# A Fourier gate on a real transform: gate weights inside the turning matmul, real inverse, inner products of channel pairs in space, tanh for sigmoid

### What was edited?

The stage computes the same with other intermediate results.

- **Transform.** `dft` holds the cosine and cosine + sine, two blocks instead of three. The real part of the transform is needed for the gate alone; the gated signal goes forward and back through cosine + sine, a real transform that is its own inverse up to the factor N. The gate is the same at a frequency and at its opposite, so the result is the real inverse; one absolute value replaces squares, sum and root.
- **Gate weights.** `cgw` is the moving side of the matmul that turns `feat` (`ps[2]`, `cgT`), so the channels are already mixed when the cosine transform is applied.
- **Inner products.** By Parseval's relation the norms and products of a head's rows are taken over the places, times N: two Squares with a running sum on ScalarE and one reduction on VectorE. The imaginary softmax has equal inputs and gives one half each; the imaginary mix is half the sum of `feat` and `fp`.
- **Sigmoid** is (1 + tanh(x/2))/2: the halves of `cg2_w` and `cg2_b` are made at L1525, the 1 is added in the gating instruction, the last half is in the scale of the absolute value.
- **Order.** The turns of `x1C` stand behind the convolution and ahead of everything else. A Gelu on a column of parameters stands ahead of ScalarE's wait for the convolution. VectorE evacuates `T` earlier, and `featT` and `gT` in ScalarE's place. The gate branch is turned and added apart from the attention branch. Fillers: 3 becomes 1 ahead of the convolution, 4 becomes 1 + 1 + 2 in the stage, 7 behind it stays.

Left out below: widths (`dft`, two of `co` and `co + si`, `gated`, `gT`), the place of `cgT` and the names of the semaphore counts (`FFT_MM`, `TURNED`, `TO_T`).

```
@@ -735,7 +736,7 @@
...
-            keep_busy(3, bank=6)
+            keep_busy(1, bank=6)
...
@@ -745,44 +746,49 @@
                               skip_group_check=True)
             last.then_inc(S["conv_mm"], 1)
-            pe.wait_ge(S["feat"], 1)
-            for t in range(PT):
-                last = tr(ps[2][:, t * P:t * P + P], feat[:, t * P:t * P + P], ident)
-            last.then_inc(S["fft_mm"], 1)
-            pe.wait_ge(S["late_in"], LATE)
-            mm(ps[5][:, 0:N], cst_("swap"), feat, start=True, stop=True).then_inc(S["swap_mm"], 1)
-            pe.wait_ge(S["fft_ev"], FFT_EV["featT"])
-            for t in range(PT):
-                last = mm(ps[3], featT[:, t, :], dft[:, t, 0:2 * N], start=(t == 0), stop=(t == PT - 1))
-            last.then_inc(S["fft_mm"], 1)
-            pe.wait_ge(S["fft_ev"], FFT_EV["f2"])
-            pe.wait_ge(S["pool_bd"], 6)
-            mm(ps[6][:, 0:N], cgw, F2[:, 0:N], start=True, stop=True).then_inc(S["fft_mm"], 1)
-            mm(ps[4], cst_("swap"), F2, start=True, stop=True).then_inc(S["swap_mm"], 1)
             pe.wait_ge(S["x1_ready"], 2 * BG)
             for g in range(BG):
                 for t in range(PT):
-                    last = tr(ps[0][:, (t * BG + g) * P:(t * BG + g + 1) * P],
+                    last = tr(ps[4][:, (t * BG + g) * P:(t * BG + g + 1) * P],
                               x1C[:, g * N + t * P:g * N + t * P + P], ident)
             last.then_inc(S["toT_mm"], 1)
-            keep_busy(4)
-            pe.wait_ge(S["gated"], 2)
-            for a in range(2):
-                for t in range(PT):
-                    last = tr(ps[7][:, (a * PT + t) * P:(a * PT + t + 1) * P],
-                              gated[:, a * N + t * P:a * N + t * P + P], ident)
+            pe.wait_ge(S["feat"], 1)
+            pe.wait_ge(S["pool_bd"], 6)
+            for t in range(PT):
+                last = mm(ps[2][:, t * P:t * P + P], feat[:, t * P:t * P + P], cgw, start=True, stop=True)
             last.then_inc(S["fft_mm"], 1)
-            pe.wait_ge(S["fft_ev"], FFT_EV["gT"])
-            for n, (a, t) in enumerate(((0, 0), (0, 1), (1, 0), (1, 1))):
-                last = mm(ps[2], gT[:, a, t, :], dft[:, t, a * N:a * N + 2 * N], start=(n == 0), stop=(n == 3))
+            for t in range(PT):
+                last = tr(ps[3][:, t * P:t * P + P], feat[:, t * P:t * P + P], ident)
             last.then_inc(S["fft_mm"], 1)
+            mm(ps[5][:, 0:N], cst_("swap"), feat, start=True, stop=True).then_inc(S["swap_mm"], 1)
+            mm(ps[7][:, 0:N], cst_("swap"), feat, start=True, stop=True).then_inc(S["swap_mm"], 1)
+            pe.wait_ge(S["cgT_ev"], 1)
+            for t in range(PT):
+                last = mm(ps[6][:, 0:N], cgT[:, t, :], dft[:, t, 0:N], start=(t == 0), stop=(t == PT - 1))
+            last.then_inc(S["fft_mm"], 1)
+            pe.wait_ge(S["turned"], TURNED["featT"])
+            for t in range(PT):
+                last = mm(ps[1][:, 0:N], featT[:, t, :], dft[:, t, N:2 * N], start=(t == 0), stop=(t == PT - 1))
+            last.then_inc(S["fft_mm"], 1)
+            keep_busy(1, bank=0)
+            pe.wait_ge(S["gated"], 1)
+            for t in range(PT):
+                last = tr(ps[3][:, t * P:t * P + P], gated[:, t * P:t * P + P], ident)
+            last.then_inc(S["fft_mm"], 1)
+            pe.wait_ge(S["turned"], TURNED["gT"])
+            for t in range(PT):
+                last = mm(ps[2][:, 0:N], gT[:, t, :], dft[:, t, N:2 * N], start=(t == 0), stop=(t == PT - 1))
+            last.then_inc(S["fft_mm"], 1)
+            keep_busy(1)
+            pe.wait_ge(S["abs"], 1)
+            for t in range(PT):
+                last = tr(ps[0][:, t * P:t * P + P], gatef[:, t * P:t * P + P], ident)
+            last.then_inc(S["toT_mm"], 1)
+            keep_busy(2)
             pe.wait_ge(S["abs"], 2)
-            for n, src in enumerate((outf, gatef)):
-                for t in range(PT):
-                    last = tr(ps[1][:, (n * PT + t) * P:(n * PT + t + 1) * P], src[:, t * P:t * P + P], ident)
+            for t in range(PT):
+                last = tr(ps[6][:, t * P:t * P + P], outf[:, t * P:t * P + P], ident)
             last.then_inc(S["toT_mm"], 1)
@@ -1220,29 +1226,28 @@
                 else:
                     squares(item)
+            af(small[:, 40:41], par_("gate_b"), ACT.Gelu).then_inc(S["act_own"], 1)
             act.wait_ge(S["bn_ready"], 1)
             act.wait_ge(S["conv_mm"], 1)
             af(feat, ps[0][:, 0:N], ACT.Gelu, bias=small[:, 13:14], scale=small[:, 12:13]).then_inc(S["feat"], 1)
-            act.wait_ge(S["fft_mm"], FFT_MM["featT"])
-            af(featT.rearrange("p t n -> p (t n)"), ps[2][:, 0:PT * P], ACT.Copy).then_inc(S["fft_ev"], 1)
-            act.wait_ge(S["fft_mm"], FFT_MM["f2"])
-            af(F2, ps[3], ACT.Copy).then_inc(S["fft_ev"], 1)
+            act.wait_ge(S["fft_mm"], FFT_MM["cgT"])
+            af(cgT.rearrange("p t n -> p (t n)"), ps[2][:, 0:PT * P], ACT.Copy).then_inc(S["cgT_ev"], 1)
+            act.wait_ge(S["feat"], 1)
+            af(scr[:, 0:N], feat, ACT.Square, accum_out=small[:, 16:17]).then_inc(S["norms"], 1)
+            act.wait_ge(S["swap_mm"], 2)
+            af(scr[:, N:2 * N], ps[7][:, 0:N], ACT.Square, accum_out=small[:, 17:18]).then_inc(S["norms"], 1)
             act.wait_ge(S["fft_mm"], FFT_MM["cg"])
-            own.link(af(cg, ps[6][:, 0:N], ACT.Gelu, bias=small[:, 15:16], scale=small[:, 14:15]))
-            af(cg, cg, ACT.Sigmoid, bias=par_("cg2_b"), scale=par_("cg2_w")).then_inc(S["cg_act"], 1)
-            act.wait_ge(S["l2_sum"], 1)
-            af(small[:, 18:20], small[:, 16:18], ACT.Sqrt).then_inc(S["l2_std"], 1)
-            act.wait_ge(S["fft_mm"], FFT_MM["gT"])
-            af(gT.rearrange("p a t n -> p (a t n)"), ps[7], ACT.Copy).then_inc(S["fft_ev"], 1)
+            af(cg, ps[6][:, 0:N], ACT.Gelu, bias=small[:, 15:16], scale=small[:, 14:15]).then_inc(S["cg_act"], 1)
+            act.wait_ge(S["cg_act"], 1)
+            af(cg, cg, ACT.Tanh, bias=small[:, 1:2], scale=small[:, 0:1]).then_inc(S["cg_act"], 1)
+            act.wait_ge(S["l2"], 1)
+            af(small[:, 18:20], small[:, 18:20], ACT.Sqrt).then_inc(S["l2"], 1)
             act.wait_ge(S["sm2_in"], 1)
-            af(small[:, 28:32], small[:, 28:32], ACT.Exp).then_inc(S["sm2_exp"], 1)
+            af(small[:, 28:30], small[:, 28:30], ACT.Exp).then_inc(S["sm2_exp"], 1)
+            act.wait_ge(S["fft_mm"], FFT_MM["inv"])
+            af(gatef, ps[2][:, 0:N], ACT.Abs, scale=0.5 / N).then_inc(S["abs"], 1)
             act.wait_ge(S["sum_sq"], 1)
             af(outf, outf, ACT.Sqrt).then_inc(S["abs"], 1)
-            act.wait_ge(S["fft_mm"], FFT_MM["inv"])
-            af(gated, ps[2], ACT.Square).then_inc(S["inv_sq"], 1)
-            act.wait_ge(S["sum_sq"], 2)
-            af(gatef, gatef, ACT.Sqrt, scale=1.0 / (N * N)).then_inc(S["abs"], 1)
             ln_std(1)
@@ -1523,6 +1528,8 @@
...
+            link(ts_(small[:, 0:1], par_("cg2_w"), 0.5, None, ALU.mult))
+            link(ts_(small[:, 1:2], par_("cg2_b"), 0.5, None, ALU.mult))
...
@@ -1531,6 +1538,7 @@
...
+            link(ts_(small[:, 22:23], par_("tau"), float(N), None, ALU.mult))
...
@@ -1543,52 +1551,49 @@
                 v_.tensor_copy(image(x1C[:, g * N:g * N + N]), xp[:, g, 3:19, 3:19]).then_inc(S["x1_ready"], 1)
-            Fp, fp = ps[4], ps[5][:, 0:N]
-            dve.wait_ge(S["fft_ev"], FFT_EV["f2"])
-            sm = small
-            link(v_.tensor_tensor_reduce(scr, F2, F2, 1.0, 0.0, ALU.mult, ALU.add, sm[:, 16:17]))
-            dve.wait_ge(S["swap_mm"], 2)
-            link(v_.tensor_copy(mixed, Fp))
-            link(v_.tensor_tensor_reduce(scr, mixed, mixed, 1.0, 0.0, ALU.mult, ALU.add, sm[:, 17:18]))
+            sm, fp = small, ps[5][:, 0:N]
+            dve.wait_ge(S["toT_mm"], TO_T["x1"])
+            link(v_.tensor_copy(T, ps[4]))
+            dve.wait_ge(S["fft_mm"], FFT_MM["featT"])
+            v_.tensor_copy(featT.rearrange("p t n -> p (t n)"), ps[3][:, 0:PT * P]).then_inc(S["turned"], 1)
+            dve.wait_ge(S["feat"], 1)
+            dve.wait_ge(S["swap_mm"], 1)
+            link(v_.tensor_tensor_reduce(mixed[:, 0:N], feat, fp, 1.0, 0.0, ALU.mult, ALU.add, sm[:, 21:22]))
+            imag = mixed[:, N:2 * N]
+            link(tt_(imag, feat, fp, ALU.add))
+            link(stt(imag, imag, 0.25, imag, ALU.mult, ALU.mult))
+            dve.wait_ge(S["norms"], 2)
+            ts_(sm[:, 18:20], sm[:, 16:18], float(N), 1e-6, ALU.mult, ALU.add).then_inc(S["l2"], 1)
             link(v_.tensor_copy(sm[:, 20:21], sm[:, 16:17]))
-            link(v_.tensor_tensor_reduce(scr, F2, mixed, 1.0, 0.0, ALU.mult, ALU.add, sm[:, 21:22]))
-            link(v_.tensor_tensor_reduce(scr[:, 0:N], F2[:, N:2 * N], mixed[:, 0:N], 1.0, 0.0, ALU.mult, ALU.add,
-                                         sm[:, 22:23]))
```

(74 more changed lines are left out.)

### What did one profiled run look like?

One profiled execution on the slowest core, in us unless ns is written; L12 is line 12 of the kernel. 1 busy time (PEld: TensorE's weight loads), 2 busy tenths in 40 slices (PEclk: granted clock), 3 DMA queues, 4 the chain that ended last, 5 costly groups with the idle time before them and its releaser, 6 DMA issues.

```text
span 349.6 us, 5850 instructions
## 1 busy us (share of the span) xinstructions
PE 291.1 (83%) x1958; PEld 169.0 (48%) x1958; DVE 166.3 (48%) x431; ACT 147.4 (42%) x328; POOL 54.0 (15%) x61
## 2 busy tenths in 40 slices
PE   6989999996858899898999779777976887678873
PEld 2333333453423589888983355675432542225421
DVE  3243336610675757886756455212603573125830
ACT  1267677703723563645632420211123594144940
POOL 3114836510000600033000002222000000000001
PEclk9889999999989999999999956999999999879999
DMA  3964200000000000000000000000010000000000
GB/s 97 229 119 100 71 3 1 2 2 0 2 0 0 1 2 0 2 2 0 0 2 0 0 2 0 0 0 3 0 19 18 0 0 0 17 17 0 0 0 30
DMA packets 4193, 6.47 MB, mean 18 GB/s; under 512 B 1318, under 2 KB 3750, under 8 KB 3885
## 3 DMA queue, kind: packets, MB, share of 16 engines
q1 hardware_dynamic: 3910, 5.84, 7.4%
q10 hardware_dynamic: 264, 0.37, 0.3%
HBM read 5.95 MB, written 0.26 MB: 18 GB/s over the span
## 4 chain that ended last, share of the span: by engine, by line
PE 27%; DVE 12%; issue 8%; ACT 4%; DMA 4%; POOL 2%; SPq 2%; DVEq 1%; POOLq 0%
DMA recB<-rec_b 4%; PE ps L516 3%; PE ps L1012 2%; PE ps L883 2%; ACT arena L1378 2%; PE ps L877 2%; DVE rmax L1840 2%; PE ps L1124 2%; POOL arena L475 1%; PE ps L1004 1%; PE ps L1102 1%; PE ps L923 1%; SPq L377 1%; PE ps L894 1%; PE ps L1131 1%
## 5 line engine op out<-in xcount | busy, mean ns | idle before, releaser
L516 PE MATMUL ps<-xC,cstb 128*128 128x512 f32 x106 | 52.1, 639 | 0.0
L516 PEld LDWEIGHTS ps<-xC,cstb 128*128 128x128 f32 x106 | 20.9, 206 | 27.2 <-issue 27.1
L631 PE MATMUL ps<-arena,cstb 32*128 32x512 f32 x128 | 22.4, 657 | 0.6 <-ACT arena L1183 0.6
L1203 ACT ACTIVATE bds<-ps 128x512 f32<-128x512 f32 x32 | 17.2, 598 | 7.4 <-PE ps L631 6.2
L485 POOL TENSOR_TENSOR arena<-w32b,cstb 128x1024 f32<-128x1024 f32 x4 | 7.6, 1895 | 63.8 <-PEq L998 49.8
L648 PE MATMUL ps<-bds,arena 128*32 128x256 f32 x160 | 17.4, 384 | 0.0
L494 POOL TENSOR_TENSOR ln_a<-tC,hC 128x512 f32<-128x512 f32 x1 | 1.3, 1267 | 104.3 <-DVE hC L1875 104.3
L1378 ACT ACTIVATE arena<-ps,rmax 128x256 f32<-128x256 f32 x32 | 14.9, 471 | 5.2 <-DVE rmax L1840 5.2
L877 PE MATMUL ps<-arena 128*128 128x160 f32 x96 | 15.3, 307 | 2.0 <-issue 1.2
L877 PEld LDWEIGHTS ps<-arena 128*128 128x128 f32 x96 | 13.4, 190 | 3.0 <-DVE arena L1703 1.6
L1395 ACT ACTIVATE arena<-ps,w2c 128x512 f32<-128x512 f32 x16 | 9.7, 688 | 11.3 <-PE ps L1124 11.3
(11 more groups left out here) (420 smaller groups left out, 609.1 us busy)
## 6 DMA issues: line engine op xcount, KB each, us to landing
toepb<-toep SPq DMA_DIRECT2D x1, 1536.0 KB
w32b<-w SPq DMA_DIRECT2D x1, 1225.0 KB
cstb<-cst SPq DMA_DIRECT2D x1, 1092.0 KB
recA<-rec_a SPq DMA_DIRECT2D x4, 128.5 KB
w1b<-moe_w SPq DMA_DIRECT2D x1, 264.0 KB
xC<-x SPq DMA_DIRECT2D x1, 256.0 KB, 2.9
w2b<-moe_w SPq DMA_DIRECT2D x1, 256.0 KB
out<-ln_a SPq DMA_DIRECT2D x1, 256.0 KB, 2.2
```

Of the source, the lines that this page charges most:

```text
L516: mm(ps[bank], ident if lhs is None else lhs, xC if rhs is None else rhs, start=True, stop=True)
L631: last = mm(bank_of(item, j), spread[rows, half, :], hats[1 + 4 * kg + bi][rows, :], start=True, stop=True)
L1203: af(home(item, j), bank_of(item, j), ACT.Square).then_inc(S["bank_act"], 1)
```

### How long did it take before?

| what | value |
|---|---|
| median of 3 runs | 355.12 us (353.54 to 357.1) |
| the profiled execution, its own time | 351.63 us |
| its span, first to last instruction | 349.6 us |
| instructions | 5850 |
| TensorE, matmuls | 291.1 us busy, 83% |
| TensorE, weight loads | 169.0 us, 48% |
| VectorE | 166.3 us, 48% |
| ScalarE | 147.4 us, 42% |
| GpSimd | 54.0 us, 15% |
| mean granted TensorE clock | 0.954 of full |

### What was predicted before the run?

No engine fills the stage; one chain passing from engine to engine bounds it. Gains of 9.95 on the chain, 1.72 ahead of the convolution and 0.71 behind total 12.4, from median 355.12 to 342.7 us; 8 in 10: 339.5 to 347.

### Did it help?

The edit saved 3.5% of the run time.

| what | before | after |
|---|---|---|
| median | 354.33 us (4 runs) | 341.25 us (339.61 to 342.39, 4 runs) |
| ratio, with 95% interval | | 0.9647 [0.9591, 0.9702] |
| the profiled execution, its time and span | 351.63, 349.6 us | 342.19, 340.2 us |
| mean granted TensorE clock | 0.954 | 0.948 |
| stage, first filler of L516/L517 to first turn of ln_b | 74.28 to 109.47: 35.19 us | 75.27 to 98.18: 22.91 us |

The changed kernel is 3.5% faster. A ratio and its interval leave disturbed, slower executions out, and a median does not. Its stage is 12.28 us shorter, and its span only 9.4. I read the stage first, then the rest of the span.

A forecast was written before the change was run, and what follows sets the result against it.

The forecast's parts named there:

- Ahead of the convolution: Fillers ahead of the convolution, 3 to 1: four records fewer, the whole 1.72 us counts; VectorE's small products cost 0.
- The cover: Ahead of the convolution: xp is ready 0.10 us before the convolution would start, so it hides none of the gain.
- The load for feat: ScalarE behind the convolution: a dummy Gelu loads the table in idle time, so feat reaches TensorE 1.30 us earlier.
- TensorE's queue: From feat to the gate's Gelu: queued matmuls sum to 2.43 us and set the limit; Gelu starts at E + 3.43.
- Gelu to Exp: ScalarE's Gelu, Tanh, Sqrt, Exp: no load before Tanh; Sqrt done at E + 6.13, Exp at E + 7.64.
- rival A: Tanh needs a table load, 1.30 us on the chain: 344.0; if Square needs one too, 346.6. Chance 0.17.
- Mixing and the end: Behind Exp: outf at E + 10.20, Sqrt done at 10.66, the LayerNorm's first instruction at E + 11.66.
- The gate's side: Gate branch up to its addition: not last, cover over 1 us at each step but Abs.
- The clock: Behind the stage: keep_busy(7) stops delaying ln_b's transposes, 0.71 us, if the clock holds; longest TensorE pause about 0.5.
- Rival B: Clock falls in the new stage or right behind it: gain 8 to 10 us, 345 to 347. Chance 0.10.
- D: Stage gains as forecast, but clock falls behind it take half or more: 349 to 353 us. Chance 0.06.
- C: Slower: with fewer fillers the clock stays at 1.2 GHz from 75 us on, 2.7 slower, 358 us. Chance 0.02.

The follow-up runs named there:

- the first experiment: Kernel before with only keep_busy(3) cut to keep_busy(1) ahead of the convolution and a Gelu ahead of ScalarE's wait: stage 31.99 us, 347.36 us.
- the filled kernel before: Kernel before with four more filler matmuls behind the inverse, in TensorE's 3.59 us pause: stage 36.91 us, 1.72 longer; 360.64 us.

### Why was the prediction right?

The forecast was 342.7 us, and 341.25 came. The stage gained 12.28 of the 12.4 forecast, and that is where the forecast can be tested; that the median comes closer to it than the profiled execution (342.19 where about 339.2 was forecast) is luck of the executions.

**Ahead of the convolution** 1.72 was forecast and 1.71 came. The cover was thinner than I had said: of the 0.10 between `xp` and the convolution the hand-over takes 0.07, and in the kernel after the wait for `xp` ends last. The term came out whole because filler and `xp` end within some hundredths of each other; by these rows one filler fewer would have gained next to nothing. The two small products ahead of VectorE's copy took 0.15 and 0.16 and cost nothing: TensorE was busy without a pause from 54 to 78 us. In the first experiment the term is there again, 1.06 where it was 2.77.

**The load for feat**, 1.30, is shown twice: hidden in the kernel before it gave 1.24, and put back on the chain of the kernel after it cost 1.28. The Trainium skill (ScalarE: Activation LUTs, What ACT_TABLE_LOAD costs) counts 2.66 us for a switch of sets; the trace disagrees, for one load more on the chain made the stage 1.28 and 1.30 longer.

**TensorE's queue**, which I had called the weakest step, put the gate's Gelu at E + 3.43, and it stands at E + 3.41. Part of that is luck: the matmuls in the queue took 2.50, not 2.43, and the hand-over to Gelu 0.20, not 0.31. The two Squares fit in front, with 0.39 to spare. The gate's weights in the turn are worth 0.88 of it, shown by undoing them. That the queue was the limit is shown by the kernel without the second swap, where Gelu comes at E + 3.08. A 256-column swap streams 0.43, and 0.34 of it came back in the stage, because from there on the copy of `cgT` holds up the weight load.

**Gelu to Exp.** Tanh needs no load of its own, so rival A fell: Sqrt at E + 5.92 and its end at 6.12 (forecast 6.13), Exp's end at 7.63 (7.64). What A would have cost is what Sigmoid costs, 1.30. The Trainium skill (ScalarE: Activation LUTs, Table sets: the hidden batching unit) has no Tanh in the gelu set's line; the trace disagrees with that list, for Tanh starts at 84.55 behind Gelu's 83.95 + 0.56 with no load between.

**Mixing and the end.** outf was ready at E + 10.25 (10.20), Sqrt done at 10.70 (10.66), and the reduction started at 11.75 instead of 11.66. The 0.09 are spread over these steps, each some hundredths. The gate's side was last nowhere. Of the five stretches in the table only the first, and a part of the second and third, have a run of their own (1.28, 0.88 and the 1.30 for Sigmoid). The remaining 6.4 rest on the two traces and on that the steps fit.

**The clock.** 0.71 was forecast for keep_busy(7) and measured, in the kernel after and in the filled kernel before. My reason was too simple, though. I argued from one pause, a fall after 3.59 and none after 2.00. The runs show a fall after pauses of at most 2.34, and one after 2.00. "TensorE's longest pause is about 0.5" was true enough (0.63), but it is true through the fillers in the stage, which I had counted as nothing but queue; without them 2.07 of the gain went, in one execution. Rival B thus had its place right and its price nearly (2.4 to 4.4 us of the gain), and came in the experiment instead of in the change.

**Outside the stage** 2.88 of 12.28 us were given back in the profiled execution, some of what D described: 1.89 behind the stage, with two short falls more, and 0.99 ahead of it. The 0.99 goes with the clock of the first 30 us, which in four other traces of changed kernels is 0.89, as before. The two short falls are in both traces of the kernel after and not in the one of the kernel before; whether they come from the change isn't shown. The same code took 313.1 to 321.6 us in the other kernels, and by the medians the gain was 13.1 in one comparison and 10.6 in the other, one on each side of the stage's 12.28. C did not come near: from 30 us up to the stage and through it the clock held. Which executions get the short falls stays open.
